# Planning the first expert layer in halves, with expert units on partitions and up weights loaded per tile

### What is the reference?

```python
def _L0_ffn_ref(h, gate_w, gate_b, w1, b1, w2, b2):       # E = 8, D = 128, hidden 512
    C = max(1, math.ceil(1.25 * T / E))
    x = h.reshape(T, D)
    probs = jax.nn.softmax(x @ gate_w + gate_b, axis=-1)
    idx = jnp.argmax(probs, axis=-1)
    prb = jnp.take_along_axis(probs, idx[:, None], axis=1)[:, 0]
    one_hot = jax.nn.one_hot(idx, E, dtype=jnp.float32)
    pos = (jnp.cumsum(one_hot, axis=0) * one_hot).sum(-1).astype(jnp.int32) - 1
    kept = pos < C
    buf = jnp.zeros((E, C, D)).at[idx, jnp.where(kept, pos, C)].set(x, mode='drop')
    hmid = jax.nn.relu(jnp.einsum('ecd,edf->ecf', buf, w1) + b1[:, None, :])
    ybuf = jnp.einsum('ecf,efd->ecd', hmid, w2) + b2[:, None, :]
    y = ybuf[idx, jnp.minimum(pos, C - 1)] * (prb * kept)[:, None]
    return jnp.nan_to_num(y.reshape(B, L, D), nan=0.0, posinf=10000.0, neginf=-10000.0)

x = x + _L0_ffn_ref(_layernorm(x, axis=-1), L0_ffn_gate_w, L0_ffn_gate_b, ...)
```

### What does the change do?

The first expert layer becomes one block that follows a plan, as the last two do. Tokens are taken in two halves of 32 tiles: norm, logits, routing, dispatch (32 sends a half, straight out of the normalised buffer, with no staging copies) and 40 expert tiles a half; the plan sets one fixed order of work on each engine from assumed durations, and puts the second half's routing and sends and the first half's combination beside other work. The routing picks by rank instead of a loop over experts; a token over capacity gets weight 0 instead of no row, so its result rows are written and the blank fill of the result buffer goes. In the expert run the up weights of the tile's expert are the stationary operand, so that units come out on partitions: the hidden tile isn't transposed, and bias and relu are one ScalarE operation for each of four chunks. The up weights and biases of a tile are loaded from memory into one of four buffers, 128 rows of 516 values, for each of the 80 tiles. The setup of the group graph layer (softmax of five weights, degrees) moves into this block, and the first loads of the routed layer move to the start and the end of the graph layer before it. Constant loads broadcast to 127 partitions are cut in two, of 15 and 112.

```diff
+class GcnSetup:
...
+        link(dve.tensor_reduce(deg, self.adj[:, :, :], AX.X, ALU.add))
+        yield
...
         @block.sync
         def _(sp):
+            next_weights.load(sp)
             sp.wait_ge(zeroed, 6)
...
                                    load(adj2, adj2_in, conv2_done), None, None], NG)
+            for t in range(D_WAYS):
+                next_weights.load_tile(sp, t)
 
...
+    def load(self, sp):
+        for buf, name in ((self.route[:, :], "L1_ffn_route_id"), (self.wi[:, :], "L1_ffn_Wi"), (self.bi[:, :], "L1_ffn_bi"),
+                          (self.wo[:, :, :], "L1_ffn_Wo")):
+            sp.dma_start(buf, self.g_in[name]).then_inc(self.loaded, 16)
+
...
+    def load_tile(self, sp, t):
+        if t == 0:
+            sp.wait_ge(self.loaded, self.LOADS)
+            sp.wait_ge(self.bias_stored, 16)
+            for u in range(2):
+                sp.wait_ge(self.stored[u], 16 * LAYERS * W_CUTS // 2)
+        e = sp.value_load(self.route[:, t:t + 1], min_val=0, max_val=ROUTES - 1)
+        sp.dma_start(self.wt[t % D_WAYS][:, :], self.of_route[bass.ds(e, 1), :, :].rearrange("o p f -> (o p) f")
+                     ).then_inc(self.tile_in[t % D_WAYS], 16)
...
-            for buf, src in ((route[:, :], g_in["L1_ffn_route_id"]), (wi[:, :], g_in["L1_ffn_Wi"]),
-                             (bi[:, :], g_in["L1_ffn_bi"]), (wo[:, :, :], g_in["L1_ffn_Wo"])):
-                sp.dma_start(buf, src).then_inc(loaded, 16)
-            weights.all_stored(sp)
-            sp.wait_ge(loaded, 64)
-            for t in range(T):
-                k = t % D_WAYS
-                if t >= D_WAYS:
-                    sp.wait_ge(h2_ready, t - D_WAYS + 1)
...
-                sp.dma_start(wt[k][:, :], weights.of_route[bass.ds(e, 1), :, :].rearrange("o p f -> (o p) f")).then_inc(w_in[k], 16)
+            for t in range(D_WAYS, T):
+                sp.wait_ge(h2_ready, t - D_WAYS + 1)
+                weights.load_tile(sp, t)
...
+def half_tiles(h, top_k=2):
+    return top_k * HALVES[h][1] + SPARE
+def first_tile(h, top_k=2):
+    return sum(half_tiles(i, top_k) for i in range(h))
+def all_tiles(top_k=2):
+    return first_tile(len(HALVES), top_k)
 EXPERTS = {
-    "B": Experts("B", "L0_ffn", 1, 512, L0_CAPACITY, "relu", E * L0_CAPACITY // P),
+    "B": Experts("B", "L0_ffn", 1, 512, L0_CAPACITY, "relu", all_tiles(1)),
...
+    per_tile = m.act == "relu"
+    w_up = None if per_tile else sc.sb("w_up", [P, E, H])
     w_gate = sc.sb("w_gate", [P, E, H]) if m.gated else None
...
+class TopOneRoute:
+
+    STEPS, CHOSEN = 18, 3
...
+        link(dve.tensor_reduce(over, equal, AX.X, ALU.add))
+        dve.scalar_tensor_tensor(weight, over, float(m.capacity), inv, ALU.is_le, ALU.mult)
...
+class ReluRun(ExpertRun):
+    W_SLOTS = 4
+    def __init__(self, nc, sc, *args, ring, banks, room_free):
+        super().__init__(nc, sc, *args, ring, room_free=room_free)
+        self.pUp, self.pH, self.pX, self.pY = banks[0:2], banks[2], banks[3], banks[4]
...
+        self.wt = [sc.sb(f"wt{u}", [P, self.m.hidden + len(self.m.chunks)]) for u in range(self.W_SLOTS)]
...
+    def sp(self, sp):
+        experts = TileExperts(sp, self.m, self.TILE_E, self.route.routed)
+        def load(t):
+            if t % 2 == 0:
+                self.load(sp, t // 2)
+        def load_weights(t):
+            e = experts.of(t, 0)
+            if t >= self.W_SLOTS:
+                sp.wait_ge(self.hT_ready, t - self.W_SLOTS + 1)
+            src = self.weights_of[bass.ds(e, 1), :, :].rearrange("o p f -> (o p) f")
+            sp.dma_start(self.wt[t % self.W_SLOTS][:, :], src).then_inc(self.w_in[t % self.W_SLOTS], 16)
+        return {0: load, 12: load_weights}
+    def pe(self, pe):
+        nc, m = self.nc, self.m
+        C = len(m.chunks)
+        experts = TileExperts(pe, m, self.TILE_E, self.route.routed)
+        def turn(t):
+            pair = t // 2
+            pe.wait_ge(self.x_in[pair % self.SLOTS], 16 * (pair // self.SLOTS + 1))
+            if t >= 1:
+                pe.wait_ge(self.xT_ready, t)
+            nc.tensor.transpose(self.pX[:, 0:P], self.xt[pair % self.SLOTS][:, t % 2, X0:X0 + D],
+                                self.ident[:, :]).then_inc(self.turned, 1)
+        def up(t):
+            pe.wait_ge(self.w_in[t % self.W_SLOTS], 16 * (t // self.W_SLOTS + 1))
+            pe.wait_ge(self.xT_ready, t + 1)
+            if t >= 2:
+                pe.wait_ge(self.hT_ready, t - 1)
+            for c, (f0, nf) in enumerate(m.chunks):
+                last = nc.tensor.matmul(self.pUp[t % 2][:, c * P:(c + 1) * P], self.wt[t % self.W_SLOTS][:, f0:f0 + nf],
+                                        self.xT[t % 2], start=True, stop=True)
+            last.then_inc(self.up_done, 1)
+        def down(t):
+            e = experts.of(t, 1)
...
+            for c in range(C):
+                last = nc.tensor.matmul(self.pY[:, (t % 2) * D:(t % 2 + 1) * D], self.hT[t % 2][:, c, :],
+                                        self.w_down[:, bass.ds(e, 1), c, :].rearrange("p o d -> p (o d)"),
+                                        start=(c == 0), stop=(c == C - 1))
...
+        return phases(None, turn, None, up, None, None, None, down)
+    def act(self, act):
+        nc, m = self.nc, self.m
+        def turn(t):
+            act.wait_ge(self.turned, t + 1)
+            if t >= 2:
+                act.wait_ge(self.up_done, t - 1)
+            nc.scalar.activation(self.xT[t % 2], self.pX[:, 0:P], ACT.Copy).then_inc(self.xT_ready, 1)
+        def relu(t):
+            act.wait_ge(self.up_done, t + 1)
+            act.wait_ge(self.w_in[t % self.W_SLOTS], 16 * (t // self.W_SLOTS + 1))
+            if t >= 2:
+                act.wait_ge(self.down_done, t - 1)
+            for c in range(len(m.chunks)):
+                last = nc.scalar.activation(self.hT[t % 2][:, c, :], self.pUp[t % 2][:, c * P:(c + 1) * P], ACT.Relu,
+                                            bias=self.wt[t % self.W_SLOTS][:, m.hidden + c:m.hidden + c + 1])
+            last.then_inc(self.hT_ready, 1)
+        return phases(None, None, turn, None, None, None, relu)
+    def dve(self, dve):
...
+        return {8: read, 10: tails, 11: finish}
...
+def plan_relu(plan, pace):
+    n, slots, f = all_tiles(1), ExpertRing.SLOTS, 1.92
...
+        load, tails = ("xB", 0, 2 * pair), ("xB", 10, 2 * pair)
...
+        plan.add(k(12), "SP", 0.6, [k(6, ReluRun.W_SLOTS), last_step("rB%d" % (t >= first_tile(1, 1)), TopOneRoute.STEPS)], seen=3.5, rank=r[12])
+        plan.add(k(3), "PE", 0.88, [k(2), k(6, 2), k(12)], rank=r[3])
+        plan.add(k(6), "ACT", 1.05, [k(3), k(7, 2)], rank=r[6])
+        plan.add(k(7), "PE", 0.9, [k(6), ("xB", 8, 2 * pair - 1)], rank=r[7])
+        if t % 2 == 1:
+            plan.add(k(8), "DVE", 0.65, [k(7), early(11, 2)], rank=r[8])
+            plan.add(k(11), "DVE", 2.55, [k(8), tails, early(9, slots)], rank=r[8] + 0.7)
+            plan.add(k(9), "POOL", 2.56, [k(11)], seen=4.7, rank=r[9])
+def plan_of_first_experts():
+    plan = Plan()
+    f = 1.92
+    half = [n for _, n in HALVES]
+    for h in range(len(HALVES)):
+        start = 40.0 * h
+        pieces = range(first_group(h) // PIECE_GROUPS, (groups_of(h)[-1] + 1) // PIECE_GROUPS)
+        for i, q in enumerate(pieces):
+            plan_norm(plan, f"nB{q}", q, start + 3 * i, (f"nB{q - 1}", PieceNorm.STEPS - 1, None))
+        plan_logits(plan, "B", h, lambda g: start + 5 + 2.2 * (g - first_group(h)),
+                    lambda g: [(f"nB{g // PIECE_GROUPS}", PieceNorm.STEPS - 1, None)]
+                    + ([last_step("rB0", TopOneRoute.STEPS)] if h else []))
+        plan_top_one_route(plan, h, start + 22)
+    first = 80.0
+    middle, end = first + f * half_tiles(0, 1), first + f * all_tiles(1)
+    plan_dispatch(plan, "B", 0, 30.0, 1.28, (), TopOneRoute, 1)
+    plan_dispatch(plan, "B", 1, first, (middle - 6 - first) / half[1], [("dB0", 0, half[0] - 1)], TopOneRoute, 1)
...
+    pace = Pace()
+    pace.run(all_tiles(1), first, end)
+    plan_relu(plan, pace)
+    for h in range(len(HALVES)):
+        name, other = f"cB{h}", f"cB{h - 1}"
+        last = first_tile(h + 1, 1) - 1
+        for g in groups_of(h):
...
+            plan.add((name, 0, g), "SP", 0.5, ([("xB", 9, last)] if g == first_group(h) else []) + free, seen=2.6, rank=r)
+            plan.add((name, 2, g), "DVE", 0.72, [(name, 0, g)], rank=r + 3.0)
+            plan.add((name, 3, g), "DVE", 0.62, [(name, 2, g)], rank=r + 3.8)
+            plan.add((name, 4, g), "DVE", 0.62, [(name, 3, g)], rank=r + 4.5)
+    return plan.solve()
+def first_experts(nc, g_in, X, STATS, MEAN, R, SHIFT, ident, banks, rows, result, filled, fills, also, setup_C):
+    with ExitStack() as stack:
+        sc = Scope(nc, stack, "B")
+        m = EXPERTS["B"]
...
+        ring = ExpertRing(sc, ROW)
...
+        experts = ReluRun(nc, sc, m, TILE_E, rows, result, ident, route, dispatch, weights, loaded, 16 * len(loads),
```

(63 more changed lines are left out.)

927 lines of the change are left out of this document (333 added, 594 removed).

### What did one profiled run look like?

One profiled execution on the slowest core, in us unless ns is written; L12 is line 12 of the kernel. 1 busy time (PEld: TensorE's weight loads), 2 busy tenths in 40 slices (PEclk: granted clock), 3 DMA queues, 4 the chain that ended last, 5 costly groups with the idle time before them and its releaser, 6 DMA issues. The chain is left out here.

```text
span 2151.3 us, 39689 instructions
## 1 busy us (share of the span) xinstructions
PE 1627.5 (76%) x10754; PEld 1315.3 (61%) x10754; DVE 1236.5 (57%) x3922; ACT 928.3 (43%) x2416; POOL 992.3 (46%) x999
## 2 busy tenths in 40 slices
PE   3999975029992589699977565999689986874782
PEld 1777764017771479599954353777567665753672
DVE  5999965118996576645558865322862227721443
ACT  1444432213330434244458553666656545621341
POOL 3999930744441550011100176776127761377663
PEclk9999975559996689899998666999889977975897
DMA  9970030511112561066652012222312232121634
GB/s 211 282 175 2 2 69 5 173 34 42 54 49 81 153 220 25 16 188 189 190 150 72 9 53 70 77 82 80 94 36 82 75 106 62 54 78 56 193 94 139
DMA packets 214613, 205.80 MB, mean 96 GB/s; under 512 B 47488, under 2 KB 179037, under 8 KB 213001
## 3 DMA queue, kind: packets, MB, share of 16 engines
q1 hardware_dynamic: 188729, 145.10, 25.6%
q0 software_dynamic: 25680, 58.17, 8.1%
HBM read 121.10 MB, written 87.02 MB: 97 GB/s over the span
## 5 line engine op out<-in xcount | busy, mean ns | idle before, releaser
L2716 POOL DMA_INDIRECT dram_H_result<-Z_y,Z_place x144 | 143.0, 993 | 141.8 <-DVE Z_y L2702 106.1
L2571 POOL DMA_INDIRECT dram_F_result<-Z_y,Z_place x144 | 142.5, 990 | 140.0 <-ACT Z_y L2541 107.2
L2333 POOL DMA_INDIRECT dram_F_rows<-Z_XM,Z_F_rows x128 | 124.3, 971 | 160.2 <-DVE Z_F_rows L2292 119.7
L2556 DVE TENSOR_TENSOR Z_act_h<-Z_h,psum 128x341 f32<-128x341 f32 x144 | 73.6, 511 | 174.7 <-PE psum L2484 159.0
L801 POOL TENSOR_TENSOR all_X<-all_X,all_L_ffn_bo 128x128 f32<-128x128 f32 x64 | 29.1, 455 | 258.5 <-DVE D_lnb L120 258.5
L2333 POOL DMA_INDIRECT dram_H_rows<-Z_XM,Z_H_rows x128 | 122.9, 960 | 40.7 <-issue 38.0
L116 DVE BATCH_NORM_STATS2 all_STATS<-all_X 128x6 f32<-128x128 f32 x512 | 121.0, 284 | 34.9 <-DMA all_X<-in_x 7.7
L1556 POOL DMA_INDIRECT dram_B_result<-B_y,B_place x80 | 78.5, 981 | 129.4 <-DVE B_y L1543 90.2
L2695 DVE TENSOR_TENSOR Z_h<-psum,Hw_b_down 128x128 f32<-128x128 f32 x144 | 40.3, 291 | 161.3 <-PE psum L2646 72.6
L2504 PEld LDWEIGHTS psum<-Fw_w_down,Z_hT 128*128 128x128 f32 (+1 forms) x864 | 112.1, 196 | 32.8 <-issue 12.0
L2504 PE MATMUL psum<-Fw_w_down,Z_hT 128*128 (+1 forms) x864 | 125.9, 283 | 7.2 <-ACT Z_y L2541 5.2
(11 more groups left out here) (424 smaller groups left out, 4762.7 us busy)
## 6 DMA issues: line engine op xcount, KB each, us to landing
D_wt<-dram_D_weights SPq DMA_DIRECT2D x64, 514.0 KB, 3.5
dram_F_rows<-all_blank SPq DMA_DIRECT2D x1, 9504.0 KB, 55.6
dram_H_rows<-all_blank SPq DMA_DIRECT2D x1, 9504.0 KB, 77.4
Z_xt<-dram_F_rows SPq DMA_DIRECT2D x72, 132.0 KB, 2.3
Z_xt<-dram_H_rows SPq DMA_DIRECT2D x72, 132.0 KB, 2.4
D_w<-in_L_ffn_Wr POOLq DMA_DIRECT2D x8, 1024.0 KB, 6.2
dram_D_weights<-D_w POOLq DMA_DIRECT2D x8, 1024.0 KB, 5.0
Z_part<-dram_F_result SPq DMA_DIRECT2D x32, 256.0 KB, 3.0
```

The costliest lines, as they stand in the source:

```text
L2333: pool.indirect_dma_start(self.rows.rearrange("n c -> (n c)").unsqueeze(1), bass.IndirectOffsetOnAxis(ap=self.ROWS[:, t, k:k + 1], axis=0) ...
L2571: pool.indirect_dma_start(self.result, bass.IndirectOffsetOnAxis(ap=self.place[v][:, t % 2:t % 2 + 1], axis=0), self.y[u][:, t % 2, :], No ...
L2716: pool.indirect_dma_start(self.result, bass.IndirectOffsetOnAxis(ap=self.place[v][:, i:i + 1], axis=0), self.y[u][:, i, :], None, bounds_c ...
```

### What were the times without the change?

| | us |
|---|---|
| time, median of 3 runs | 2141.3 |
| the profiled execution | 2153.12, span 2151.3, mean granted clock 0.851 |
| TensorE busy | 1627.5 (76%) |
| VectorE busy | 1236.5 (57%) |
| ScalarE busy | 928.3 (43%) |
| GpSimd busy | 992.3 (46%) |
| bytes moved by DMA | 205.80 MB, 96 GB/s over the span |

### What was expected?

TensorE was taken to bound the expert tiles, with GpSimd close behind. The expert layer's 138 us and 8 us from later layers, 146 in all, off 2141.3 gave about 1996 us, range 1968 to 2035.

### Faster or slower?

New time over old: 0.9419, so faster.

The changed kernel takes 2015.54 us, the median of 4 runs (2014.59 to 2016.43), against 2141.36 for the one before in the same comparison: ratio 0.9419, 95% interval 0.9391 to 0.9447, 126 us less. The forecast was 1996 with a range of 1968 to 2035. The profiled execution after took 2015.25 us, with a span of 2013.4 and a mean granted clock of 0.879; the one before lay 12 us above its own median, so that the spans differ by 138.

What follows compares the result with a forecast made beforehand.

Steps and rivals of the forecast that it cites:

- routed 42 us into the layer: Expert layer's start: the first half's normalisation, logits and routing were to be done 42 us after the stage's start.
- Its 32 sends: Ahead of the expert tiles: only the first half's 32 sends, 0.98 us each plus about 0.30 issue, 41 us.
- From there to the first tile: Between first half's sends and tiles: rows sent at 83 us, landed and loaded at 93 us after the stage's start.
- The tail: Behind the expert tiles: tiles end at 243 us, second half combined about 25 us later, near 268.
- close but not the bound: GpSimd in the expert layer: 144 sends, 184 us from about 42 us, ending at 226 us, ahead of TensorE.
- the tiles at 150 us: Expert tiles: TensorE's busy 187 us minus 41.5 us of transposes leaves 146, say 150 with the clock's start.
- Four buffers: Weight loads, one a tile, about 21 MB in 150 us: four slots should hide them.
- an exposed landing in each tile: Rival: SyncE's fixed order exposes each weight load, 5.4 us a tile, 432 us for 80, about 2280 us; slower overall 0.03.
- the moved setup and the early loads: Later layers: next layer's setup leaves its head, about 8 us; early routed-layer loads save a few more; together 8 counted.
- 138 were forecast: Whole first expert layer: from 406 us to near 268 us, 138 us less.

### Why was the prediction right in direction and 20 us too hopeful?

**The main cause.** The kernel went from 2141.4 to 2015.5 us because the expert layer, which ran as stages one behind another, now runs in two halves beside each other, and because the transposes of the hidden tile left TensorE. The layer fell from 405.6 to 291.4 us in the traces, 114 of the 138 us between the two traces (126 between the medians). Its four parts:

- Norm, logits and routing ahead of the first send fell from 79.3 to 45.1 us. The second half's now run beside the sends. The routing itself was rewritten too, and no run tells the two apart.
- From the first send to the first up product it fell from 92.8 to 51.2 us. With the second half's sends put ahead of the tiles again, the next layer began 36 us later, so most of this part is shown by a run.
- The tiles fell from 190.0 to 170.2 us. With the transposes' TensorE work put back, the layer took 18.4 us more and the kernel 2042.25 us, 21 us more by its ratio to the kernel before.
- The tail behind the tiles fell from 43.5 to 24.9 us. The first half is combined among the tiles now; no run undid that alone.

**The steps that held.** The first half was forecast to be routed 42 us into the layer, a figure with no sum behind it, and was at 45. Its 32 sends were forecast at 41 us and took 40.5 (mostly 0.96 us each and 0.30 between two; the 0.30 is in the trace of the kernel before as well, though not in the row that the forecast named for it, whose issue time is 11.6 us over 76 sends). From there to the first tile 10 were forecast, 10.7 measured. The tail was forecast at 25 and is 24.9. GpSimd, with 144 sends in the layer, was forecast to be close but not the bound, and that held.

That the first row load can't start with the last send's end is in the trace too: GpSimd's last send of the half ends at 384.10 us and the load is issued at 385.50. The Trainium skill, page "Perfetto Trace Analysis", section "DMA Instruction — SWDGE (GPSIMD)", says that such an instruction's end in a profile is the end of descriptor generation, not of the transfer. By that rule the last transfer is still on its way in the 1.4 us, and the trace agrees: these sends land 2.4 us behind their issue in the median, the last was issued at 383.14, and the sum is 385.5.

**The step that missed: the tiles at 150 us.** They took 170 (394.8 to 565.0). The forecast took TensorE's busy time without the transposes, 146 us, and 4 us for the clock's start as the time of the stretch. TensorE's need was nearly right: 1.91 us a tile where nothing is waited for, 153 for 80. What was wrong is that nothing else would hold it. The pace falls from 20.5 tiles in the first 40 us to 17.75 in the last, which are at full clock. Two ways of counting put the holes at 16 us: the 79 steps from the first tile's up product to the last one's take 167.5 us instead of 151, and 35 us of TensorE work added to the tiles cost only 18.7 us.

What makes them, told by that stretch of 167.5 us:

- Not the weight loads. With 76 of the 80 left out the stretch is 164.3 us instead of 167.5. Four buffers hid nearly all of a 258 KB load for each 2.1 us tile, as forecast. The forecast's rival, an exposed landing in each tile, would have cost 282 us more by its own sum.
- Not GpSimd. With the second half's sends all ahead of the tiles, 25 fewer among them, the stretch is 166.4 us.
- VectorE's work and the fixed order together, for half of it. The plan reckons with 2.55 us for finishing a pair on VectorE, and the combination of the first half goes between the finishes, so the order that it freezes is already slower than TensorE: solved with its own durations the plan has 159.8 us for this stretch, and 150.5 with 1.5 us entered for the finish. With four of the finish's operations left out and the order kept, the stretch is 166.2 us: the engine is quicker, but each engine still follows the old order. With the order solved for a finish of 1.5 us and the work kept, it is 168.0: now TensorE waits 3.7 us in all, up to 0.92 at once, for VectorE's read of the output, against 1.9 us. With both it is 159.4, and the last window of 40 us runs at 1.93 us a tile. Neither edit alone would have shown it.
- The hand-overs between TensorE and ScalarE, perhaps, for some of the rest. Between 515 and 525 us TensorE stands once for the relu, 0.40 us, once for the copy of the turned rows, 0.49 us, and once for a weight load, 0.54 us. With one more buffer at each hand-over, and the plan solved with them, the stretch is 162.7 us, though the tail grew by 3 us and the kernel's time stayed at 2015.75. That plan's own stretch is 3.2 us shorter, so order and buffers aren't told apart, and how this and the part above add up wasn't tried. About 3 us at the weight loads are in the remainder, and a slow start: from 394 to 399 us the granted clock was 0.59, and from the start of the first two tiles' up products to what followed them it took 3.4 us, where two groups at full clock take 1.8. The exact split stays open.

**The layers behind.** 8 us were forecast for the moved setup and the early loads, as one sum. The two layers gained 16: 11.4 in the graph layer, 4.6 in the routed one, whose early loads no run undid alone. The forecast put the move's price in the expert layer at nothing, and it has one. With the setup put back at the graph layer's head, that layer took 9.6 us more, the tiles began 5.3 us earlier and the expert layer ended 3.5 us earlier, so the move nets 6 us. ScalarE shows why, 380 to 396 us (start and duration; in square brackets the idle time ahead and its releaser):

```profile
387.42 0.21 ACT L440 ACTIVATE C_fusion<-C_fusion 128x5 f32<-128x5 f32 x1 [10.82 <-DVE C_fusion L454]
387.64 1.28 ACT L444 ACT_TABLE_LOAD   x1
393.96 0.26 ACT L444 ACTIVATE C_deg<-C_deg 128x64 f32<-128x64 f32 x1 [5.03 <-DVE C_deg L467]
394.12 0.26 ACT L2045 ACTIVATE B_xT<-psum 128x128 f32<-128x128 f32 x1
```

TensorE turned the first rows at 387.79 us. ScalarE could copy them only at 394.12, as the root of the degrees stands ahead of it in its order and waits for VectorE's reduction of 4.4 us. Of the 10.7 us between the last send and the first product, 6.3 are this wait; with the setup put back, the 10.7 were 4.9. So the forecast of 10 was met by luck: the landing and the load that it gave as reasons take about half of it.

**The sum.** The layer gained 114 us where 138 were forecast: 20 of the missing 24 are the tiles, 3 the first route. The layers behind gained 8 more than forecast, 7.5 came in stretches whose work didn't change, and the spans differ by 12 us more than the medians, since the execution profiled before (2153.12) lay that much above its median. So the sum of the trace, 138, stands beside 126 measured. That the whole missed by 20 us, just as the tiles did, is a coincidence: in the traces the layers behind and the spread made up for most of it, and the high execution before takes it away again.

### What carries over to other kernels?

When a change takes work from the busiest engine, don't give the stretch that engine's remaining busy time: count what the second busiest does in it, here VectorE at 135 of 170 us. Look at pace (tiles in 40 us) rather than busy share: TensorE was shown 95% busy in a stretch with 16 us of holes. Where the order of work is solved from assumed durations, ask the plan for its own time of the stretch; here that was 160 us, and the forecast said 150. Such an order kept its holes here when the work got shorter, and a better order gained nothing while the work was still there; change both, then measure. Work moved out of a later layer's head was not free here, and is free only where no engine has the first item of a critical chain queued behind it.

### What did the runs show that was not expected?

- Loads of 258 KB for every tile, at a DMA share of 0.66 to 0.77 and about 200 GB/s beside 101 GpSimd operations, cost 80 tiles about 3 us in all.
- Two edits, a shorter finish on VectorE and a plan solved for it, changed the time from the first up product to the last by -1.3 and +0.5 us alone, and by -8.1 together.
- 35 us of TensorE work, spread over 80 tiles, cost 18.7 us; and it came with an even pace, 17 tiles in each of three windows of 40 us, where without it they ran 19.9, 19, 17.75.
